# A GNN kernel: sums gathered one round ahead in the node layers, unit vectors made once in the setup, some square roots moved to ScalarE, a bias added by two matmuls

### What does this kernel compute?

```python
# layer 0, on edges
rhat = edge_vec * rsqrt(sum(square(edge_vec), -1, keepdims=True) + 1e-12)
Y1 = SQ3 * rhat
h = silu(_ln(edge_scalars @ rw1 + rb1, rg1, rbe1))
h = silu(_ln(h @ rw2 + rb2, rg2, rbe2))
...
# layer 0, on nodes: the second product of the feed-forward part
os_, ov = _eq_lin(sc, fv, f2_ws, f2_bs, f2_wv)      # s @ ws + bs, and the vectors
...
# layers 1 to 3, on nodes (here 3)
agg_s = segment_sum(mid_s, edge_dst, n) * inv_nn
agg_v = segment_sum(mid_v, edge_dst, n) * inv_nn
pre_s = sc_s + agg_s @ lin2_ws * ...
pre_v = sc_v + ...
scalars, gates = silu(pre_s[:, :64]), sigmoid(pre_s[:, 64:96])
out = concatenate([scalars, gates[:, :, None] * pre_v])
...
# after each layer
x = (y - y.mean(-1)) * rsqrt(y.var(-1) + 1e-5)      # y = x + out
```

### Which lines change?

In `node_layer` all parts but the loads and the gathers move one round later on every engine, so that round t gathers the sums of chunk t while VectorE works on chunks t - 1 to t - 3. On GpSimd, layers 2 and 3 do the gathers of chunk t and then the power of chunk t - 3 (before: t - 2). In layer 1 and in `node_pre` the power on GpSimd becomes a square root on ScalarE and a reciprocal on VectorE. The unit vectors of layer 0's edges are made once in the setup and loaded from DRAM in `edge_logits`, which drops four small VectorE operations and a third of the power's columns there. In `node_first` the bias of a product is added by two matmuls of 128 columns in the place of four of 64.

```diff
         ident = W("ident")
-        power = sb("power", [P, 3 * TILES])
+        power = sb("power", [P, 2 * TILES])
...
+        def square_root(act, s, at, n, done, steps, sig, later=0):
+            st = stats[s.quad]
+            act.wait_ge(done.sem, done.after((s.g + 1) * steps - later))
+            act.activation(st[:, at + n:at + 2 * n], st[:, at:at + n], ACT.Sqrt).then_inc(sig.sem, 1)
+
+        def flipped_bias(dve, s):
+            st = stats[s.quad]
+            dve.wait_ge(root2_sb.sem, root2_sb.after(s.g + 1))
+            dve.reciprocal(st[:, 36:40], st[:, 36:40]).then_inc(flip_step.sem, 1)
+            dve.wait_ge(flip_step.sem, flip_step.after(s.g + 1))
+            dve.scalar_tensor_tensor(st[:, 40:44], pairs(st, 24, 0), -1.0, st[:, 36:40], ALU.mult, ALU.mult) \
+                .then_inc(bias_sb.sem, 1)
...
# node_layer, SyncE
                     if with_e:
-                        pipeline(sp, chunks, [loads, (lambda s: store_nodes(sp, s, x_rows[layer + 1]), 4),
-                                              (lambda s: store_e(sp, s, layer + 1), 5)])
+                        pipeline(sp, chunks, [loads, (lambda s: store_nodes(sp, s, x_rows[layer + 1]), 5),
+                                              (lambda s: store_e(sp, s, layer + 1), 6)])
                     else:
-                        pipeline(sp, chunks, [loads, (store_out, 4)])
+                        pipeline(sp, chunks, [loads, (store_out, 5)])
...
# node_layer, TensorE
-                    stages = [(front, 0), (back, 0)]
+                    stages = [(front, 1), (back, 1)]
                     if with_e:
-                        stages = [(front, 0), (lambda s: turn_out(pe, s, TURN2), 3), (back, 0),
-                                  (lambda s: mix_out(pe, s, layer + 1, 3072), 3)]
+                        stages = [(front, 1), (lambda s: turn_out(pe, s, TURN2), 4), (back, 1),
+                                  (lambda s: mix_out(pe, s, layer + 1, 3072), 4)]
...
# node_layer, ScalarE
-                    stages = [(front, 0)]
+                    stages = [(front, 1)]
                     if with_e:
-                        stages += [(lambda s: copy_out(act, s, TURN2), 3), *[(gates, 0)][:layer - 1],
-                                   (lambda s: final_norm(act, s), 2), (lambda s: rows_out(act, s, 3072), 3)]
+                        stages += [(lambda s: copy_out(act, s, TURN2), 4), *[(gates, 1)][:layer - 1],
+                                   (lambda s: final_norm(act, s), 3), (lambda s: rows_out(act, s, 3072), 4)]
+                        if layer == 1:
+                            stages.append((lambda s: square_root(act, s, 32, TILES, sum_step, sum_steps, root2_sb), 2))
                     else:
-                        stages += [(norm_out, 2), (gates, 0)]
+                        stages += [(norm_out, 3), (gates, 1)]
...
# node_layer, GpSimd
-                    pipeline(pool, chunks, [
-                        (lambda s: gather_sums(pool, s, layer, sum_step, sum_steps), 0),
-                        (lambda s: root(pool, s, 32, TILES, sum_step, sum_steps, root2_sb), 2)])
+                    gather = (lambda s: gather_sums(pool, s, layer, sum_step, sum_steps), 0)
+                    if layer == 1:
+                        pipeline(pool, chunks, [gather])
+                    else:
+                        pipeline(pool, chunks, [
+                            gather, (lambda s: root(pool, s, 32, TILES, sum_step, sum_steps, root2_sb), 3)])
...
# node_layer, VectorE
                     if layer == 2:
-                        pipeline(dve, chunks, [(before, 0), (lambda s: final_bias(dve, s), 2), (combine, 1)])
+                        pipeline(dve, chunks, [(before, 1), (lambda s: final_bias(dve, s), 3), (combine, 2)])
+                    elif layer == 1:
+                        pipeline(dve, chunks, [(lambda s: flipped_bias(dve, s), 3), (combine, 2), (before, 1)])
                     else:
-                        pipeline(dve, chunks, [(combine, 1), (lambda s: final_bias(dve, s), 2), (before, 0)])
+                        pipeline(dve, chunks, [(combine, 2), (lambda s: final_bias(dve, s), 3), (before, 1)])
...
# node_pre: scale begins with a reciprocal; the root moves from GpSimd to ScalarE
+                        k = chain.did(dve.reciprocal(st[:, 40:48], st[:, 40:48]).then_inc(chain.sem, 1))
+                        dve.wait_ge(chain.sem, chain.after(k))
...
-                    pipeline(pool, chunks, [
-                        (lambda s: place_rows(pool, s, where, (0, 1)), 0),
-                        (lambda s: root(pool, s, 32, 2 * TILES, pre_step, pre_steps, root_sb), 0)])
+                    pipeline(pool, chunks, [(lambda s: place_rows(pool, s, where, (0, 1)), 0)])
...
-                    pipeline(act, chunks, [(front, 0), (back, 1)])
+                    pipeline(act, chunks, [
+                        (lambda s: square_root(act, s, 32, 2 * TILES, pre_step, pre_steps, root_sb), 0), (front, 1), (back, 2)])
...
# edge_logits: the squares, their sum and the scaling of the vectors go; the unit vectors are loaded
-                        a = chain.did(dve.tensor_tensor(vec_sq[s.slot][:], v, v, ALU.mult).then_inc(chain.sem, 1))
-                        chain.did(dve.tensor_scalar(st[:, 36:40], psum[:, 5, VAR:VAR + 4], 1e-5, None, ALU.add).then_inc(chain.sem, 1))
-                        dve.wait_ge(chain.sem, chain.after(a))
-                        a = chain.did(dve.tensor_reduce(st[:, 56:60], vec_sq[s.slot][:], AX_X, ALU.add).then_inc(chain.sem, 1))
-                        dve.wait_ge(chain.sem, chain.after(a))
-                        chain.did(dve.tensor_scalar(st[:, 40:44], st[:, 56:60], 1e-12, None, ALU.add).then_inc(chain.sem, 1))
-                        chain.end()
+                        dve.tensor_scalar(stats[s.slot][:, 36:40], psum[:, 5, VAR:VAR + 4], 1e-5, None, ALU.add).then_inc(var2_step.sem, 1)
...
-                        chain.did(dve.tensor_tensor(
-                            unit[s.quad][:, :, 1:6], attr[s.quad][:, :, 1:6],
-                            spread(stats[s.slot][:, 52:56], 2, [P, TILES, 5]), ALU.mult).then_inc(chain.sem, 1))
...
+                        sp.dma_start(unit[s.quad][:].rearrange("p t c -> p (t c)"), unit_dram[:, bass.ds(s.g * 6 * TILES, 6 * TILES)]) \
+                            .then_inc(units_quad[s.quad].sem, 16)
...
# node_first: the bias of the second product
-                        for t in range(TILES):
-                            to = flat[:, SCA + row_at[t]:SCA + row_at[t] + C0]
-                            pe.matmul(to, ident, W("f2_b", cols=(0, C0)), start=True, stop=False)
-                            pe.matmul(to, hid_s[:, t * P:(t + 1) * P], W("f2_s"), start=False, stop=True)
+                        for k in range(2):
+                            two_rows = flat[:, SCA + 512 * k:SCA + 512 * k + 2 * D].rearrange("p (t c) -> p t c", t=2)[:, :, 0:C0]
+                            pe.matmul(two_rows, ident, W("f2_b", cols=(0, 2 * C0)), start=True, stop=False)
+                            for t in range(2):
+                                cut = slice((k + 2 * t) * P, (k + 2 * t + 1) * P)
+                                pe.matmul(two_rows[:, t, :], hid_s[:, cut], W("f2_s"), start=False, stop=(t == 1))
...
# setup: unit vectors of all edges, [128, 392, 6], in one go
+                    sp.dma_start(vec[:], inp["vec"]).then_inc(units_in.sem, 16)
...
+                    act.activation(error[:], length[:], ACT.Sqrt).then_inc(length_sb.sem, 1)
...
+                    k = chain.did(dve.tensor_tensor(vec_sq[:], vec[:, :, 1:4], vec[:, :, 1:4], ALU.mult).then_inc(chain.sem, 1))
...
+                    k = chain.did(dve.reciprocal(inverse[:], error[:]).then_inc(chain.sem, 1))
...
+                    assert chain.did(dve.tensor_tensor(vec[:, :, 1:], vec[:, :, 1:], spread(inverse[:], 2, [P, tiles, 5]), ALU.mult)
+                                     .then_inc(chain.sem, 1)) == units_after
```

More of the change, by code:

```diff
@@ L188, in gnn_kernel @@
         pen_dram = dram("pen_dram", [1, nodes + P])
+        unit_dram = dram("unit_dram", [P, tiles * 6])
         values_dram = dram("values_dram", [chunks, P, TILES * D])
@@ L258, in gnn_kernel @@
         values_quad = [signal(f"values_quad_{k}", 16, 2) for k in range(4)]
+        units_quad = [signal(f"units_quad_{k}", 16, 2) for k in range(4)]
         tops_quad = [signal(f"tops_quad_{k}", 32, 2) for k in range(4)]
@@ L979, in node_layer @@
                 gate_sb.passed(chunks)
+            else:
+                flip_step.passed(chunks)
             for sig in (*node_in, *idx_in, *rows_in):
@@ L993, in node_pre @@
         def node_pre():
-            pre_steps, scale_steps = 2 * TILES + 4, 5
+            pre_steps, scale_steps = 2 * TILES + 4, 6
             with ExitStack() as own, nc.Block() as block:
@@ L1131, in edge_logits @@
                     for n in ("sq_1", "sq_2", "all_1", "all_2", "x_1", "x_2", "u_1", "u_2"))
```

(73 more changed lines are left out.)

26 lines of the change are left out of this document (9 added, 17 removed).

### What did one profiled run look like?

The page is one execution under the profiler, slowest core; times in us unless marked ns, Lnnn a source line. Parts: engine busy times, 40 slices in busy tenths (PEclk is TensorE's granted clock), DMA queues, the critical chain, the costliest instruction groups (busy, mean ns, idle before and its releaser), DMA issues. The chain is left out here.

```text
span 9075.1 us, 182979 instructions
## 1 busy us (share of the span) xinstructions
PE 6776.2 (75%) x42580; PEld 6022.5 (66%) x42580; DVE 6188.5 (68%) x20276; ACT 4063.2 (45%) x9706; POOL 5054.7 (56%) x4620
## 2 busy tenths in 40 slices
PE   3667777777555788888899766799956669999555
PEld 3545656555444677778788666688855568888554
DVE  4656677666655777888566576666578876666777
ACT  1334444444222344444444477544456654444344
POOL 4666666666444444444455577555456643333677
PEclk9877777777555999999999988899978789999566
DMA  7972222222588333333444466544445543443455
GB/s 129 186 159 64 68 72 69 68 67 68 120 163 170 94 96 98 98 101 93 115 128 127 136 201 191 152 125 122 119 149 170 170 135 111 114 112 108 146 159 156
DMA packets 910284, 1117.55 MB, mean 123 GB/s; under 512 B 458519, under 2 KB 546423, under 8 KB 910033
## 3 DMA queue, kind: packets, MB, share of 16 engines
q1 hardware_dynamic: 728032, 812.69, 32.4%
q0 software_dynamic: 182144, 303.64, 14.2%
HBM read 650.35 MB, written 465.65 MB: 123 GB/s over the span
## 5 line engine op out<-in xcount | busy, mean ns | idle before, releaser
L671 POOL DMA_INDIRECT agg<-seg_rows,edge_idx x1568 | 1551.0, 989 | 704.4 <-issue 510.0
L451 POOL DMA_INDIRECT erow<-e_rows,edge_idx x1176 | 1206.9, 1026 | 1310.9 <-issue 1231.6
L720 POOL TENSOR_TENSOR stats<-stats,power 128x8 f32<-128x8 f32 (+1 forms) x588 | 759.6, 1292 | 768.9 <-DVE stats L708 323.5
L400 PE MATMUL banks<-w_all,xt 128*128 128x128 f32 (+1 forms) x2352 | 542.9, 367 | 740.2 <-issue 200.5
L486 PEld LDWEIGHTS banks<-seg,mid 128*128 128x128 f32 x7840 | 936.6, 193 | 72.7 <-ACT mid_t L534 40.5
L486 PE MATMUL banks<-seg,mid 128*128 128x128 f32 x7840 | 954.1, 278 | 41.1 <-ACT mid_t L534 31.8
L400 PEld LDWEIGHTS banks<-w_all,xt 128*128 128x128 f32 x2352 | 425.8, 245 | 825.9 <-issue 804.2
L534 ACT ACTIVATE mid_t<-banks 128x512 f32<-128x512 f32 x980 | 536.8, 603 | 443.1 <-PE banks L486 400.6
L403 PE MATMUL banks<-w_all,xt 128*128 128x128 f32 x3528 | 647.9, 335 | 0.0
L403 PEld LDWEIGHTS banks<-w_all,xt 128*128 128x128 f32 x3528 | 608.9, 250 | 0.0
L498 PE MATMUL banks<-w_all,mid_t 128*128 128x161 f32 (+1 forms) x2352 | 583.6, 330 | 2.8 <-ACT res L539 2.8
(11 more groups left out here) (275 smaller groups left out, 19173.9 us busy)
## 6 DMA issues: line engine op xcount, KB each, us to landing
x_rows<-xo SPq DMA_DIRECT2D x294, 324.0 KB
xin<-x_rows SPq DMA_DIRECT2D x294, 324.0 KB
e_rows<-ets SPq DMA_DIRECT2D x294, 322.0 KB
dst_row<-in_dst_flat SPq DMA_DIRECT2D x294, 256.0 KB
xin<-in_x SPq DMA_DIRECT2D x196, 324.0 KB
seg_rows<-res SPq DMA_DIRECT2D x196, 322.0 KB
seg_rows<-res SPq DMA_DIRECT2D x98, 384.0 KB
seg_rows<-res SPq DMA_DIRECT2D x98, 338.0 KB
```

The lines of the kernel that those rows point to most:

```text
L400: pe.matmul(flat[:, to + k * cols:to + (k + 1) * cols], of[:, k * P:(k + 1) * P], W(w_s), start=True, stop=True)
L451: pool.indirect_dma_start(erow[s.quad][:, t, 0:EROW], None, table, bass.IndirectOffsetOnAxis(idx[s.slot][:, t:t + 1], 0),).then_inc(rows_i ...
L671: pool.indirect_dma_start(agg[s.quad][:, t, 0:SUM_COLS[layer]], None, seg_rows[layer], bass.IndirectOffsetOnAxis(idx[s.slot][:, t:t + 1], ...
L720: pool.tensor_tensor(st[:, at + n:at + 2 * n], st[:, at:at + n], power[:, 0:n], ALU.pow) \
```

### What were the times without the change?

| what | us |
|---|---|
| measured, median of 3 (lowest, highest) | 9044.47 (9032.63, 9096.62) |
| the profiled execution's own time, and its span | 9076.95, 9075.1 |
| busy on TensorE, VectorE, ScalarE, GpSimd | 6776.2, 6188.5, 4063.2, 5054.7 |
| gathers of sums, GpSimd L671, 1568 of them (392 in each of `node_first` and layers 1 to 3): busy, mean of one | 1551.0, 0.989 |
| GpSimd power L720, 588 of them: busy, mean of one | 759.6, 1.292 |
| GpSimd power L1214 in `edge_logits`, 100 of them: busy, mean of one | 226.0, 2.260 |
| where the L671 gathers run, from 100 us slices of the trace: `node_first`; layer 1; layer 2; layer 3 | 2.9 to 4.3 ms; 5.1 to 5.8 ms; 6.6 to 7.4 ms; 8.4 to 9.1 ms |

### Faster or slower?

Change in run time: +4.4%.

The changed kernel took 9459.63 us (median of 10 runs, 9397.18 to 9523.43) beside 9072.57 us for the kernel before (median of 10). The ratio is 1.0435, 95% interval 1.0399 to 1.0471: slower. An eleventh run of the changed kernel, 9547.88 us, was 1.6% above the fastest and is left out as a slow one. The profiled execution's span is 9459.9 us against 9075.1.

What follows compares the result with a forecast made beforehand. The prediction took the node layers to decide, chiefly a serial wait in layer 3: 9044 + 450 + 20 - 45 - 15 - 15 + 10 = 9449 us. It predicted 9450 us, range 9360 to 9530.

Steps and rivals of the forecast that it cites:

- layer 3 is held by a ring: Node layer 3: load, gathers, power, bias and `before` become serial, 11.2 us per chunk against 6.6, +450 us.
- its five terms: Node layer 3, us per chunk: to load 0.4, to gather 2.3, gathers 4.9, power and hand-over 1.5, bias and `before` 2.2.
- Why GpSimd could not slip the power in: Node layer 3: on GpSimd the power stands behind chunk t's gathers, which need the load; part of the +450 us.
- the same ring over two rounds: Node layer 2: `before` comes first in VectorE's round, so the serial chain spans two rounds, 8.0 us per chunk, +20 us.
- the gain that was hoped for: Opposite case: power never late, layer 2 at 7.0 us, layer 1 5.8, kernel near 8880 us; over 1% faster 0.06.
- -45 us forecast: Node layer 1: VectorE and ScalarE wait for each other through the square root, about 6.2 us per chunk, -45 us.
- -15 us forecast: `edge_logits`: four small operations go, mostly beside the path, -15 us.
- The rest: Setup gains about ten serial operations, +10 us; `node_pre` and the two bias matmuls, -15 us.

### Why was the prediction right on the whole, and which steps were wrong?

- **What decides: layer 3 is held by a ring (right, and the main cause).** The prediction said that the power, put behind the gathers of one more chunk, closes a ring: the last part of VectorE's round (`before`) releases the load of the row numbers, the load releases the gathers, the power stands behind them in GpSimd's order, and VectorE's next bias and `before` need the power. It priced the ring at 11.2 us per chunk from the timeline before (its five terms add up to 11.3). Measured are 10.98 us between two biases, because the power and its hand-over took 1.08 us and not 1.5, while the bias and `before` took 2.44 and not 2.2; the other three terms were within 0.1 us. Layer 3 grew from 660 to 1078 us. That is +418 us, more than the whole measured difference of +387 us between the medians. This is the main cause of the slowdown. Two runs cut the ring at different links. With the power put ahead of the gathers, which is the order on GpSimd of the kernel before, the layer took 667 us; with the power left behind them and the load allowed one round earlier, it took 661 us. The second run keeps the shift and the order whole. So neither the shift of the parts nor the power itself costs the time; the wait for the load and the place of the power behind it, both in one round, do.
- **Why GpSimd could not slip the power in (right).** In layer 3 GpSimd stood idle for 5.14 us in front of the gathers, although the variances for the power behind them had been written a whole round earlier (the operation that writes them ran at 8796.31; the gathers began at 8806.10). GpSimd did not take the power, which could run, ahead of the gathers that waited. The Trainium skill, Trainium Architecture — The Big Picture, section "Inside one NeuronCore", says that each engine has its own instruction stream and that engines meet only through semaphores. The trace agrees: the power waits for no semaphore of the gathers, and yet it ran behind them, in the order of GpSimd's own list; with the two items swapped the layer took 411 us less.
- **Layer 2: the same ring over two rounds (right in kind, 20 us too small).** The prediction said that the ring spans two rounds here, since `before` comes first in VectorE's round, and gave it 8.0 us per chunk, +20 us. Measured are 8.3 us in the stretch (600 / (363 / 5)) and +40 us for the layer (791 to 831). VectorE waited for the power in nearly every round (52.1 us in 71 waits over 600 us, 0.7 us each), as the ring asks. One turn of it in the changed kernel (L933 is the last operation of `before`):

```profile
6999.66 1.17 POOL L674 DMA_INDIRECT agg<-seg_rows,edge_idx  x1 [2.42 <-issue]
...
7004.64 1.06 POOL L723 TENSOR_TENSOR stats<-stats,power 128x4 f32<-128x4 f32 x1
...
7005.74 0.16 DVE L745 SCALAR_TENSOR_TENSOR stats<-stats 128x4 f32<-128x4 f32 x1 [0.94 <-POOL stats L723]
...
7012.95 0.16 DVE L933 TENSOR_TENSOR stats<-stats 128x4 f32<-128x4 f32 x1
...
7013.97 0.35 SPq L663 DMA_DIRECT2D edge_idx<-row_of_dram  x1
...
7016.39 1.02 POOL L674 DMA_INDIRECT agg<-seg_rows,edge_idx  x1 [2.58 <-issue]
```

From the first gather to the power are 4.98 us, to the bias 1.10, from there to the end of `before` 7.37, to the load 0.86 and to the first gather of the chunk two later 2.42: 16.73 us for two rounds, where the prediction's terms add up to 16.1. The terms that were too small are VectorE's work (forecast about 7) and the wait to the load (forecast 0.4); the power with its hand-over was too large at 1.5. With the loads one round earlier layer 2 took 742 us, below the 791 us of before, so the gain that was hoped for was there once the ring was cut.
- **Layer 1: -45 us forecast, +84 us measured (wrong in sign).** The step was that VectorE and ScalarE, each busy 4.9 us per chunk, wait for each other through the square root "at about 6.2 us"; the 6.2 is no sum of terms. That GpSimd stops being the limit was right: it is busy 3.9 us of 7.6. But the round measured 7.6 us. In 500 us, with 66 chunks, VectorE waited 120.1 us for ScalarE's root, 1.8 us per chunk. In the kernel before it waited for the power there once in 500 us, for 0.2 us; ahead of its first read of TensorE's product it waited 48.5 us for TensorE and 42.4 us for something that the trace does not name. The change also puts the bias at the front of VectorE's round, where it stood behind the next chunk's `combine` before. So almost nothing is left between the variance and its use: the root has to be done as soon as `combine` is. What holds the round is in part settled, and the timeline at the end of this section shows it: the root stands on ScalarE behind copies that wait for TensorE's last product, this product stands behind another one that waits for VectorE's first reads, and these stand behind the bias, which needs the root. One turn of this ring took 7.66 us. But cutting it did not help by itself: moving the root ahead of ScalarE's copies left the layer at 753 us, so another limit of about the same length stands beside it, and which one is open. Issuing the stores a round earlier left it at 751 us. Both at once, the bias back behind `combine`, and the power back on GpSimd in this layer weren't tried.
- **`edge_logits`: -15 us forecast, -134 us between the two profiles (a mis-sized term, partly scatter).** The step was that the four small VectorE operations that go are mostly beside the path. With such operations put back on data that nothing uses, the whole kernel took 63 and 85 us longer than two kernels beside it without them (medians; the ranges of the runs don't touch), and `edge_logits` took 55 to 76 us longer than in the kernels beside it. So such operations are not mostly beside the path; where in the round they cost is not known, nor how much of it falls in this stage, since the untouched `node_first` was 53 to 59 us longer in the same profile. The shorter power isn't the reason: with the power 12 columns wide again the stage took 1570 us, and two kernels beside it with the narrow power took 1566 and 1587 us. How much of the -134 us is real is open, since the changed stage took 1566 to 1654 us in five profiles, mean 1602, which is 57 to 145 us below the single profile of before (1711 us).
- **The rest** (setup +12 us for +10, `node_pre` and `node_first` together -8 us for -15) was near.

That the total came within 10 us of the forecast of 9450 us is luck. Layer 1 was 129 us above its forecast and layer 2 was 20 us above, while `edge_logits` was 119 us, layer 3 was 32 us and the untouched edge layer 3 was 35 us below. The forecast change was +405 us and the measured one +387 us; the kernel before took 28 us more in these runs than the 9044 us that the forecast started from, which closed the rest. The size of layer 3, which alone decides that the kernel is slower, is not luck.

Here is the round of layer 1 that the forecast got wrong, in the changed kernel. L730 is ScalarE's root, L736 and L738 VectorE's reciprocal and bias, L966 and L968 its first reads of TensorE's product in `combine`, L403 and L406 TensorE's products, L782 and L784 the first and last of ScalarE's copies:

```profile
5404.68 0.16 DVE L907 TENSOR_TENSOR stats<-agg,xin 128x4 f32<-128x4 f32 x1
...
5405.70 0.21 ACT L782 ACTIVATE ets<-xo 128x4 f32<-128x4 f32 x1 [2.57 <-remote]
...
5406.08 0.49 ACT L784 ACTIVATE ets<-banks 128x384 f32<-128x384 f32 x1
...
5406.45 0.20 ACT L730 ACTIVATE stats<-stats 128x4 f32<-128x4 f32 x1
...
5406.69 0.18 DVE L736 RECIPROCAL stats<-stats 128x4 f32<-128x4 f32 x1 [1.85 <-ACT stats L730]
5406.90 0.16 DVE L738 SCALAR_TENSOR_TENSOR stats<-stats 128x4 f32<-128x4 f32 x1
...
5407.28 0.42 DVE L966 TENSOR_TENSOR y<-banks,xin 128x256 f32<-128x256 f32 x1 [0.23 <-issue]
...
5407.62 0.55 DVE L968 TENSOR_TENSOR y<-banks,xin 128x384 f32<-128x384 f32 x1
...
5408.30 0.87 PE L403 MATMUL banks<-w_all,xt 128*128 128x128 f32 x4 [3.86 <-DVE y L968]
...
5410.26 1.06 PE L403 MATMUL banks<-w_all,xt 128*128 128x128 f32 x4
...
5411.11 1.32 PE L406 MATMUL banks<-w_all,xt 128*128 128x128 f32 x6
...
5413.36 0.21 ACT L782 ACTIVATE ets<-xo 128x4 f32<-128x4 f32 x1 [2.79 <-PE banks L406]
...
5414.11 0.20 ACT L730 ACTIVATE stats<-stats 128x4 f32<-128x4 f32 x1
...
5414.35 0.18 DVE L736 RECIPROCAL stats<-stats 128x4 f32<-128x4 f32 x1 [2.17 <-ACT stats L730]
```

VectorE had finished its part of the round at 5404.84 and stood until 5406.69, since the root was queued on ScalarE behind copies that waited themselves for 2.57 us; in the next round the trace names TensorE's product as what they waited for. From one reciprocal to the next, 5406.69 to 5414.35, each step waits for the one before it.

### What carries over to other kernels?

Before an item is put behind another one in an engine's round, follow the semaphores of what it now stands behind: if they lead back to an engine that waits for this very item, there is a ring, and its length is the sum of all its terms, divided by the number of rounds it spans. Here the gathers were moved one round ahead, but the load that releases them stayed; the prefetch has to be as deep at every link, and with the loads of layers 2 and 3 moved too, the kernel took 0.988 of the time of the kernel before beside it. A small function moved off a full engine onto the path of two others must be priced by the queue it will stand in, and not by its 0.2 us: here VectorE waited 1.8 us per chunk for it.

### What did the runs show of the hardware?

Profiles of stages whose code was the same differed by more than the whole times did. The kernel before took 9072.57, 9135.9 and 9115.12 us (medians beside the changed kernel and in the two groups of experiments), 0.7% apart, while `edge_logits` took 1566 to 1654 us in five kernels that share its code (5%) and edge layer 3 took 987 to 1028 us in all eight. Part of it goes with the group of runs: kernels of one group had 1566 and 1587 us for `edge_logits`, those of the other 1654 and 1628; `edge_softmax` took 630 to 645 us in the four kernels of the first and 608 and 612 us in the second. So a difference of 50 us between single profiles of different groups is no evidence here. The cause of it isn't known.
